# Last stage of a transformer tower: the exponential of the next tile's scores issued one sub-step earlier on ScalarE

## The diff under test

In ScalarE's program of the stage, `attend` of a tile leaves the head of its own sub-step. It is now issued in the last turn of the sub-step in front, behind that turn's `take_flip` and `grow`, and ahead of that turn's extra product, its copies (`part_up`), and what stands behind the loop: `weigh` in every fourth sub-step (four short exponentials) and `round_left` in some (one copy and four scaled ones). Where a sub-step has no turns it is issued before the loop. The other engines' programs are the same.

```diff
             for s in range(STEPS):
                 n, todo = tile_at(s), pieces(s)
                 mine, share = copies(s), -(-COPIES // 4)
-                if n is not None:
-                    attend(n)
+                coming = tile_at(s + 1)
                 if todo:
                     lift(todo[0])
                 part_up(mine[0:share])
+                if coming is not None and turns(s) == 0:
+                    attend(coming)
                 for c in range(turns(s)):
                     if c < chunks(s):
                         take_flip(n, c)
                     if c < len(todo):
                         grow(todo[c])
+                    if coming is not None and c == turns(s) - 1:
+                        attend(coming)
                     for use in extras(s)[c:c + 1]:
                         take_extra(use, (s + 2 - QUAD * LAG) // QUAD % 2)
                     part_up(mine[(c + 1) * share:(c + 2) * share])
```

## What the kernel has to compute

```python
kv_scores, indices = _pk(x, Wq_pk, pk_keys)          # top 16 of 4096 rows, softmax weights
k = jnp.einsum('bnhk,bnhkd->bnhd', kv_scores, keys_table[ind])
v = jnp.einsum('bnhk,bnhkd->bnhd', kv_scores, values_table[ind])
sim = jnp.einsum('bihd,bjhd->bhij', q, k)
sim = jnp.where(causal, sim, neg)
attn = jax.nn.softmax(sim, axis=-1)
out = jnp.einsum('bhij,bjhd->bhid', attn, v)
```

## Baseline

| | |
|---|---|
| median of 3 runs | 13709.36 us |
| profiled execution, its own time | 13704.53 us |
| its span | 13702.8 us |
| `attend` exponentials (L2511), 512 of them | 590.0 us busy, 1152 ns each |
| idle of ScalarE just before them | 141.8 us |
| `peak` maxima (L2748) on VectorE | 661.1 us busy, 1291 ns each |
| scores products (L2339) on TensorE, 1600 | 515.1 us busy, 342.7 us idle before them |
| TensorE, VectorE, ScalarE, GpSimd busy | 69%, 67%, 48%, 51% |

### Profiler output for the unedited kernel

The page is one execution under the profiler, slowest core; times in us unless marked ns, Lnnn a source line. Parts: engine busy times, 40 slices in busy tenths (PEclk is TensorE's granted clock), DMA queues, the critical chain, the costliest instruction groups (busy, mean ns, idle before and its releaser), DMA issues.

```text
span 13702.8 us, 137773 instructions
## 1 busy us (share of the span) xinstructions
PE 9409.6 (69%) x37421; PEld 4950.2 (36%) x38012; DVE 9239.2 (67%) x23139; ACT 6625.3 (48%) x13997; POOL 7008.5 (51%) x5868
## 2 busy tenths in 40 slices
PE   1557455545554656368888888888888888888887
PEld 0334122212223213224444444444444444444444
DVE  3331888888884884677666676767666676767661
ACT  0111333333331002156666666666666666666664
POOL 3000466656660000067666676666666666666662
PEclk9655677777775777589999999999999999999996
DMA  1000222222220000012121222122121212121210
GB/s 25 1 15 2 79 105 105 106 90 105 105 99 4 13 12 8 16 51 61 51 59 50 59 55 55 53 55 55 52 55 52 60 50 59 52 54 52 58 53 21
DMA packets 538566, 723.03 MB, mean 53 GB/s; under 512 B 412866, under 2 KB 420593, under 8 KB 503386
## 3 DMA queue, kind: packets, MB, share of 16 engines
q1 hardware_dynamic: 369418, 376.55, 8.9%
q0 software_dynamic: 168448, 338.54, 8.7%
HBM read 697.87 MB, written 8.42 MB: 52 GB/s over the span
## 4 chain that ended last, share of the span: by engine, by line
PE 28%; ACT 14%; DVE 7%; issue 5%; DVEq 2%; POOL 1%; another core or an unknown queue 0%; ACTq 0%; DMA 0%; POOLq 0%
PE l3m_O L2356 6%; ACT l3m_spread L2482 5%; PE l3m_S L2339 5%; PE l3m_DX L2378 4%; ACT l3m_V L2524 3%; PE l3m_acc L2388 3%; PE l3m_T L2346 3%; ACT l3m_prob L2511 2%; PE l3m_S L2378 2%; PE l3m_DX L2379 1%; PE l3m_T L2306 1%; ACT l3m_W L2528 1%; POOL l3m_got L2281 1%; DVEq L2664 1%; PE l3m_T L2324 1%
## 5 line engine op out<-in xcount | busy, mean ns | idle before, releaser
L2281 POOL DMA_INDIRECT l3m_got<-in_l_table,l3m_row x5120 | 5057.4, 988 | 2597.8 <-issue 1529.1
L2482 ACT ACTIVATE l3m_spread<-l3m_got,l3m_weight 128x128 f32<-128x128 f32 x5120 | 1927.7, 494 | 45.9 <-issue 35.8
L2388 PE MATMUL l3m_acc<-l3m_W,l3m_values 128*128 128x512 f32 x3072 | 1690.1, 632 | 215.7 <-ACT l3m_W L2528 192.9
L1262 POOL TENSOR_TENSOR m_mul<-m_st,m_wide_c 128x2048 f32<-128x2048 f32 x256 | 1157.2, 4520 | 149.9 <-DVE m_st L1415 143.7
L2757 DVE SCALAR_TENSOR_TENSOR tower_h<-l3m_O,l3m_pinv,tower_h 128x64 f32<-128x64 f32 x512 | 145.2, 284 | 1409.3 <-PE l3m_O L2356 1392.1
L1295 PE MATMUL m_W<-m_mul,tower_ident 128*128 128x512 f32 (+1 forms) x1536 | 837.8, 667 | 206.5 <-POOL m_mul L1262 205.7
L2520 ACT ACTIVATE l3m_probT<-l3m_T 128x512 f32<-128x512 f32 (+3 forms) x1280 | 679.9, 531 | 567.9 <-PE l3m_T L2346 560.6
L2528 ACT ACTIVATE l3m_W<-l3m_DX 128x512 f32<-128x512 f32 x971 | 579.8, 597 | 646.3 <-PE l3m_DX L2379 637.2
L1308 PE MATMUL m_W<-m_split,l1a_sel 128*128 128x512 bf16 x968 | 356.2, 452 | 777.8 <-DVE m_st L1415 758.5
L2356 PEld LDWEIGHTS l3m_O<-l3m_vo_g,l3m_probT 128*128 128x128 f32 x5440 | 743.6, 201 | 242.6 <-ACT l3m_probT L2520 171.3
L2356 PE MATMUL l3m_O<-l3m_vo_g,l3m_probT 128*128 128x64 f32 x5440 | 764.3, 282 | 59.9 <-ACT l3m_probT L2520 58.9
(11 more groups left out here) (695 smaller groups left out, 19781.2 us busy)
## 6 DMA issues: line engine op xcount, KB each, us to landing
m_wide_c<-l1a_c SPq DMA_DIRECT2D x256, 1024.0 KB, 4.6
l3m_got<-in_l_table,l3m_row POOLq DMA_INDIRECT x5120
l3m_values<-in_l_table SPq DMA_DIRECT2D x288, 256.0 KB
l0i_img<-in_l_x SPq DMA_DIRECT2D x4, 1024.0 KB, 8.1
l2r_x<-l2a_hT SPq DMA_DIRECT2D x8, 512.0 KB, 5.5
qp_inw<-in_q_inw SPq DMA_DIRECT2D x1, 2336.0 KB, 7.8
l_kept<-l0t_xt,l0t_row POOLq DMA_INDIRECT x128, 2.2
l1a_c<-m_mul SPq DMA_DIRECT2D x16, 128.0 KB, 2.6
```

What stands on the lines that cost most here:

```text
L1262: pool.tensor_tensor(mul[:, k % 2], st[:, k % 2], wide_c[:, k % CRING], ALU.mult).then_inc(multiplied, 1)
L2281: pool.indirect_dma_start(got[:, unit % GOT, j, :], None, table, bass.IndirectOffsetOnAxis(ap=row[:, unit // QUAD % RING, unit % QUAD, j:j ...
L2388: pe.matmul(acc[:], values[:, tile, :], W[:], start=(tile == 0), stop=(tile == TILES - 1)).then_inc(blended, 1)
L2482: copy = act.activation(spread[:, unit % 2, :, j], got[:, unit % GOT, j, :], ACT.Copy, scale=weight[:, g % RING, t, j:j + 1])
```

## Expected

The prediction took TensorE's waits for ScalarE's exponential, 375 us of idle, as what could be had. Gains of 75 (weighing), 55 (copy) and 30 us (extra product), less 40 us (late maxima), made 120 us: 13590 us, range 13500 to 13700.

## Timing with the edit

The kernel now needs 1.4% less time.

The changed kernel took 13520.15 us (median of 4 runs, 13509.32 to 13526.94) beside 13716.21 us for the kernel before: a ratio of 0.9857, 95% interval 0.9841 to 0.9872, or 196 us less. Measured once more on another chip, it was 13524.90 to 13728.48 us, ratio 0.9852 (0.9837 to 0.9867). ScalarE's 13997 instructions are the same, in another order. (The 196 us are the difference of the two medians; the two profiled executions differ by 178 us.)

What follows compares the result with a forecast made beforehand.

Steps and rivals of the forecast that it cites:

- the 375 us of idle: TensorE's idle for ScalarE's exponential between 7500 and 13600 us, 374.6 us, taken as all there was to be had.
- TensorE waits for ScalarE there, and the hold-up is what the exponential steps over: In the stage's chain to the next scores, an earlier exponential cuts TensorE's idle; sum 120 us gained, 0.9%.
- The weighing exponentials, 75 us: Four short exponentials ahead of the scores' exponential in 128 sub-steps, 1.16 us hold-up, taken as 0.6 us each: 75 us gained.
- The extra product, 30 us: In some 60 sub-steps the exponential fills ScalarE's wait for an extra product: 0.5 us each, 30 us gained.
- the copy, 55 us: One scaled copy, about 0.3 us, ahead of the exponential in about 384 sub-steps; half counts, 55 us gained.
- The late maximum, a loss of 40 us: ScalarE waits for VectorE's maximum with weighing and copies behind it: 76 late sub-steps at 0.5 us, 40 us lost.
- The way to the other side, VectorE setting the pace: Shallow tiles: maximum late in half the sub-steps, blocked ScalarE work holds up TensorE 0.5 us each: 13800 us; slower: 0.11.

## Afterwards

### Why the prediction was right, and where its sum was off

The kernel became 196 us faster (1.4%), because ScalarE's exponential of the next scores stopped queueing behind work that nothing waited for at that moment; TensorE's idle until that exponential fell from 474.2 to 229.7 us. The prediction had 13590 us, 120 us of gain, in a range from 13500 to 13700 us, and measured was 13520 us. So the direction and the path were right, and the size was short by 76 us: one term was missing, one loss did not come, and the range held with 20 us to spare. The prediction also took the 375 us of idle that it had read between 7500 and 13600 us for all that could be had; over the whole stage it was 474.2 us.

- *TensorE waits for ScalarE there, and the hold-up is what the exponential steps over.* Right. Four versions of the change, each stepping over other parts, cut TensorE's idle until the exponential by 75, 168, 77 and 226 us and the time by 57, 124, 65 and 176 us: 0.74 to 0.84 of the idle each time. (With the new place in the odd sub-steps alone it was 27 us of idle and 25 us of time.) With the four short weighing exponentials issued twice in front of it, 148 us of ScalarE work more, the kernel took 185 us longer, though ScalarE is busy only 48% of the span (67% of this stage). With them issued twice behind it, the kernel took 82 us longer than the changed one. The Trainium skill, "PSUM — Partial Sum Buffer", section "Engine vs sequencer instructions", says that the queues of ScalarE, VectorE and GpSimd are strict FIFO. By that rule an instruction without an urgent reader delays an urgent one behind it by as long as it takes itself, and the 1.16 us between the start of the first weighing exponential and that of the scores agree.
- *The weighing exponentials, 75 us.* Right in size, as far as the difference of two runs can say: the version that steps over them and the five ScalarE copies of `round_left` gained 124 us, the one that steps over the five copies alone 57, so 67 us are theirs, with about 20 us of doubt on each of the two. The reason given, that they fall into ScalarE's idle before the next flip copy, held as well: that idle fell from 82 us (0.66 us each) to 0.2 us. It also sets the limit, and a second dose behind the exponential, with no such idle left to fall into, cost 82 us. How much of the 67 us came by TensorE's clock is not known (see below).
- *The term that was missing: `round_left`.* This is the step that failed. The sum listed what the exponential steps over as three things (weighing, a copy, an extra product) and passed over the five ScalarE copies that run in 48 sub-steps at their end, in front of the exponential's old place. They held it up by 1.69 us each time, where the weighing exponentials took 1.16 us, and stepping over them alone gained 57 us.
- *The extra product, 30 us, and the copy, 55 us.* Together 85 us, measured 65 with the new place kept to the sub-steps that step over these alone. In that version TensorE's idle fell by 41 us at the extra products and by 35 us at the lone copies; at 0.84 us of time for each us of idle, as measured for the version, that is an estimated 34 and 30 us. So the extra product was priced about right, and the copy at nearly twice its worth. In the whole change the lone copies bring still less idle, 177.1 to 162.3 us, and 152 of the 162 us that stay stand behind late maxima.
- *The late maximum, a loss of 40 us* (ScalarE at the new place stands waiting for VectorE, with copies and weighing behind it). Not there. Late maxima rose from 76 to 125, and ScalarE's idle for them from 141.1 to 235.4 us. Yet with the old order kept in the odd sub-steps, where 89 of the 125 are, the gain was 176 us and not more than the 196 us of the change, and TensorE's idle behind the late maxima of these sub-steps was the same in the old order (175 us) and in the new (173 us). What did grow is VectorE's share of the wait in general: 157 us of TensorE's idle stood behind late maxima before, 205 us after.
- *The way to the other side, VectorE setting the pace.* It did not turn the sign: the maximum came late in a quarter of the sub-steps and not in half. But VectorE's lateness is what the change left over. With VectorE's maximum moved ahead of its sum over a gathered unit, the late maxima fell from 125 to 20 and the changed kernel gained another 93 us (13427.58 us); the same move on the kernel before gained 115 us alone. With the maximum still further ahead, behind the search, the kernel took 13392.05 us, ratio 0.9755 to the kernel before.
- *TensorE's clock,* of which the prediction says nothing. It is no rival cause, but it may have a part. Over the stage the granted clock was 0.948 before and 0.955 after, which is 792 and 667 us at the lower level (1.2 GHz), and TensorE's instructions, set kind against kind, were 59 us shorter in sum. How much of that is on the path was not taken apart. The version that steps over extra products and copies alone gained its 65 us with more time at the lower level than before (819 us), so the gain does not need it.

The corrected sum is 67 (weighing) + 57 (`round_left`) + 65 (extras and copies) = 189 us, beside 196 measured.

### What to carry to other kernels

On an engine that works in the order written, list everything between the last instruction that an urgent one depends on and the urgent one itself, for every kind of sub-step, and price it all; a busy share of 48% of the span, or 67% of the stage, does not show what that queue holds up. Move the urgent instruction ahead of work with slack, but not ahead of another urgent one: one place further, in front of the grown piece that feeds TensorE's next product, gave back 154 of the 196 us. Then look at what the moved instruction waits for now; the engine that supplies it often has an order of its own to mend (here 93 us more, and 133 us with the maximum moved furthest).

### What the runs showed of the hardware

TensorE's clock can make a hold-up longer. In the kernel with the weighing twice in front, TensorE stood idle 2.49 us, and in the stretch behind it, 11163 to 11167 us, the granted clock was 0.50 (1.2 GHz): eight scores products took 3.78 us instead of 1.99. With an idle of 1.33 us at the same tile in the kernel before they took 1.99 us at full clock. Over the whole stage the mean of these products (gathered heads) was 685 ns in that kernel against 633 before and 634 after, and the granted clock was 0.93 against 0.95 and 0.96. The Trainium skill has such a fall in "TensorE: Matmul & The Clock Gate", section "HAM oscillation — how this bites in real kernels", for waits on DMA transfers: the wait throttles the engine and the next work starts cold. The rows above agree, with a wait for ScalarE in place of one for a DMA.

The change itself shortened TensorE's time at 1.2 GHz from 792 to 667 us of the stage (worked out from the granted clocks 0.948 and 0.955 of the trace's clock records, over 7624 and 7445 us). Single groups show little of it: the products of L2388 averaged 632 ns before and after, the transposes of L2346 294 and 292 ns. All of TensorE's groups together were 59 us shorter. Nor does the clock follow the one idle time in front of it alone. At the next tile with `round_left`, TensorE had the same two short idle times, 0.47 and 0.58 us, ahead of it in both kernels; the granted clock was 0.50 before

```profile
11059.00:11061.00 2.00, 2.00 (x7) 1.63 (x8) 0.47 (x3) 2.00 (x6) 1.39 (x3) 0.50 0.14 43
```

and 1.00 after:

```profile
10934.00:10936.00 2.00, 1.42 (x9) 1.07 (x9) 0.39 (x2) 1.94 (x2) 1.58 (x2) 1.00 0.20 64
```

What decided between the two was not settled.
